# The first cross-attention's opening work placed between the last segments of the self-attention

### Which function is being tuned?

```python
x = x + _L0_attn_ref(_layernorm(x), w_q, w_k, w_v, w_o)
x = x + _L0_xattn_ref(_layernorm(x), ctx_1024, ctx_1024, fside, mask, ...)
# L0_attn: 16 heads of 8; q and k RMS-normalised per head; tanh soft cap at 50;
#   causal softmax; probs @ v; y @ w_o.T
# L0_xattn: 16 heads of 8, 77 context rows a batch
#   q = query @ wq + bq; k = ctx @ wk + bk; v = ctx @ wv + bv
#   attn = softmax(q k^T / sqrt(8) + (1 - mask) * -1e9) * group_prob
#   out = attn @ v @ wo + bo
# after them: a quantised feed-forward, a second attention, a second
#   cross-attention and a mixture of experts, each added to x in the same way
```

### Which lines change?

Each part's engine program becomes a `run(after)`, where `after` holds pieces of the next part. Only the self-attention calls any, in its last three segments (14: `l` absent; 15: `l` and `h` absent; 16: only `p` present); the other parts are wrapped alike and keep their order. The calls are:

- segment 14: statistics and roots of cross quad 0 (DVE, POOL), its normalising (ACT), and the clearing of value buffer 0 (POOL);
- segment 15: statistics and roots of quad 1, context turning, its copy, keys, the four key copies, masks of quad 0, and the turning of the normalised input;
- segment 16: input copy, values, queries of quad 0, and half of the normalising of quad 1.

Then come, before `stage.enter` on PE, ACT and DVE, the scores of quad 0 and the context and keys of quad 1. The loads of quads 0 and 1 are issued once the self-attention has been entered, and the clearing of value buffer 1 comes behind GpSimd's entry. The cross-attention's tiles that the moved pieces write lie behind the self-attention's in SBUF; two PSUM banks change places.

The diff, cut to its core:

```diff
--- before.py
+++ after.py
...
         engine.sem_inc(self.core.entered, 1)
 
+    def last(self, engine, name):
+
+        engine.wait_ge(self.named[name], 1 + UNIT * (self.core.n_batch // QUAD))
+
+    def wait_x(self, engine, n):
+
+        engine.wait_ge(self.x_out, 1 + UNIT * n)
+
     def over(self, engine):
 
         engine.wait_ge(self.x_out, 1 + UNIT * (self.core.n_batch // QUAD))
...
+def segments(engine, n_quads, segment, led=False):
 
 
     fixed = lambda t: Quad(1 + UNIT * t, t % 2)
     n_loops = (n_quads - 4) // 2
-    segment(None, fixed(0), None, fixed(1))
+    if not led:
+        segment(None, fixed(0), None, fixed(1))
...
+        def run(after):
+            stage.enter(dve)
+
+            def segment(c, h, p, l):
+                if l:
+                    statistics(l)
+                elif h:
+                    stage.wait_x(dve, 2)
+                    dve.wait_ge(core.opened, 2)
+                    after["statistics"](0)
+                elif c:
+                    after["statistics"](1)
...
+                if p:
+                    divide(p, 2)
+                    divide(p, 3)
+                if c and not h:
+                    after["masks"](0)
+                elif not c and not h:
+                    after["values"]()
+                if h:
+                    newton(True)
...
+            def segment(c, h, p, l):
+                if p:
+                    for m in range(4):
+                        mask(p, m)
+                if c:
+                    halves(c)
+                    second_rest(c)
+                if l:
+                    ln.rsqrt(pool, l)
+                elif h:
+                    pool.wait_ge(core.opened, 2)
+                    after["roots"](0)
+                elif c:
+                    after["roots"](1)
+                if p:
+                    for m in range(4, NM):
+                        mask(p, m)
+                if p and h and not l:
+                    after["blank"]()
+
...
+                if h:
+                    queries_copy(h, 1)
+                    squares(h)
+                if p:
+                    tanh(p, 7, True)
+                if c:
+                    tanh(c, 0, p)
+                if p:
+                    exp(p, 7)
+                if p and not c:
+                    after["input"]()
+                    after["normalise"](1, (0, 1))
+                if c:
+                    for m in range(1, 4):
+                        tanh(c, m, p)
+                        exp(c, m - 1)
+                    exp(c, 3)
+                    tanh(c, 4, p)
+                    tanh(c, 5, p)
+                if l:
+                    input_copy(l, c)
+                elif h:
+                    act.wait_ge(core.opened, 2)
+                    after["normalise"](0, (0, 1))
+                elif c:
+                    after["context"]()
+                if c:
+                    tanh(c, 6, p)
+                    exp(c, 4)
+                if p:
+                    out_copy(p)
+                if c:
+                    exp(c, 5)
+                if l:
+                    queries_copy(l, 0)
+                elif h:
+                    after["normalise"](0, (2, 3))
+                elif c:
+                    after["keys"]((0, 1))
+                if c:
+                    exp(c, 6)
+                if c and not h:
+                    after["keys"]((2, 3))
+
+            first = Quad(1, 0)
+            input_copy(first, None)
+            queries_copy(first, 0)
...
+                if p:
+                    values(p, 6, True)
+                    values(p, 7, True)
+                if p and not c:
+                    after["values"]()
+                if h:
+                    if c:
+                        pe.wait_ge(sem["kqT"], c.at + UB * 3)
+                    values_in(h)
+                if p:
+                    turn_values(p, 2)
+                if l:
+                    if c:
+                        pe.wait_ge(sem["kqT"], c.at + UNIT)
+                    else:
+                        pe.wait_ge(sem["qk_evac"], l.at)
+                    turn_input(l)
+                elif c and not h:
+                    pe.wait_ge(core.opened, 2)
+                    after["context"]()
+                if p:
+                    turn_values(p, 3)
+                if p and not c:
+                    after["queries"]()
+                if c:
+                    scores(c, 5, p)
+                    scores(c, 6, p)
+                    values(c, 0, p)
+                    values(c, 1, p)
+                    values(c, 2, p)
...
+                if c:
+                    turn_values(c, 0)
+                if l:
+                    queries(l, 0)
+                elif c and not h:
+                    after["keys"]()
+                if p:
+                    project(p)
...
+                    keys(h, 2)
                 elif c:
+                    after["input"]()
...
-def l0_cross(core, psum, before, inp):
+def l0_cross(core, psum, before, inp, late, early):
...
+    core.place(late)
+    score = sb("score", [P, RING, H * NCTX])
+    gated = sb("gated", [P, 2, H * NCTX])
+    pT = sb("pT", [P, 2, J, 4 * P])
+    yT = sb("yT", [P, QUAD * P])
+    v_late = sb("v1", [P, QUAD * H, VW])
+    core.place(early)
...
-    v = pair("v", [P, QUAD * H, VW])
-    score = sb("score", [P, RING, H * NCTX])
-    gated = sb("gated", [P, 2, H * NCTX])
+    v = [sb("v0", [P, QUAD * H, VW]), v_late]
     mx, den, rden = sb("mx", [P, 2, H]), sb("den", [P, 2, H]), sb("rden", [P, 2, H])
-    pT = sb("pT", [P, 2, J, 4 * P])
-    yT = sb("yT", [P, QUAD * P])
-    PV, MISC, TURN, S_BANK = 0, 1, 2, 4
+    PV, MISC, TURN, S_BANK = 1, 0, 2, 4
     heads = lambda ap: ap.rearrange("p (h m) -> p h m", m=NCTX)
...
-    def sync(sp):
+    def sync(sp, quads):
         rows = lambda name, t: inp[name].rearrange("b s d -> s b d")[:, t * QUAD:(t + 1) * QUAD, :]
-        for t in range(N_QUADS):
+        for t in quads:
...
+            before.last(pe, "tanh")
+            scores(first, 0, None)
+            turn_context(second, first)
+            scores(first, 1, None)
+            keys(second)
+            scores(first, 2, None)
+            turn_input(second)
+            stage.enter(pe)
+            segments(pe, N_QUADS, segment, led=True)
+
+        def lead_context():
+            before.last(pe, "kqT")
+            turn_context(first, None)
+
+        return dict(run=run, context=lead_context, keys=lambda: keys(first), input=lambda: turn_input(first),
+                    values=lambda: values_in(first), queries=lambda: queries(first, None))
...
+            queries_copy(first, None)
+            context_copy(second, first)
+            normalise(second, (2, 3))
+            exp(first, 0)
+            stage.enter(act)
+            segments(act, N_QUADS, segment, led=True)
+
+        return dict(run=run, normalise=lambda n, two: normalise(quads[n], two),
+                    context=lambda: context_copy(first, None), keys=lambda two: keys_copy(first, two, None),
+                    input=lambda: input_copy(first, None))
...
+            stage.enter(pool)
+            pool.memset(v[1][:], 0.0).then_inc(sem["blank"], 1)
+            segments(pool, N_QUADS, segment, led=True)
+
+        def blank():
+            pool.memset(v[0][:], 0.0).then_inc(sem["blank"], 1)
+
+        return dict(run=run, roots=lambda n: roots(quads[n], None), blank=blank)
...
+            masks(second, None)
+            before.last(dve, "x_out")
+            maximum(first, 0)
+            subtract(first, 0, None)
+            stage.enter(dve)
+            dve.wait_ge(sem["blank"], 2)
+            segments(dve, N_QUADS, segment, led=True)
+            dve.wait_ge(sem["x_out"], 1 + UNIT * N_QUADS)
+
+        def lead_values():
+            dve.wait_ge(sem["blank"], 1)
+            values_copy(first, None)
+
+        return dict(run=run, statistics=lambda n: statistics(quads[n], None), masks=lambda n: masks(quads[n], None),
+                    values=lead_values)
...
-        core.place(free)
-        x0 = l0_cross(core, psum, a0, inp)
...
         @block.tensor
         def _(pe):
             a0.begin(pe)
-            for stage in (prep, a0, x0, f0, a1, x1, m):
-                stage.tensor(pe)
+            prep.tensor(pe)
+            parts = [stage.tensor(pe) for stage in (a0, x0, f0, a1, x1, m)]
...
             prep.sync(sp)
             a0.follow(sp, x0)
+            x0.sync(sp, range(2))
             x0.follow(sp, f0)
-            x0.sync(sp)
+            x0.sync(sp, range(2, n_batch // QUAD))
```

More of the change, by code:

```diff
@@ L513, in second_rest, with run @@
                 pool.tensor_copy(parts[w][:, :, LO[w][1], :], parts[w][:, :, LO[w][0], :]).then_inc(sem["parts"], UNIT // 2)
[L515 to L530, removed]
+        def run(after):
+            stage.enter(pool)
[18 more added lines that the diff above has]
+                    after["blank"]()
+            ln.rsqrt(pool, Quad(1, 0))
```

(279 more changed lines are left out.)

1229 lines of the change are left out of this document (510 added, 719 removed).

### What does the profiler show before the change?

How to read it: one execution, slowest core, us unless ns; L and a number is a source line. 1 busy time by engine, 2 the same in 40 slices (tenths; PEclk the granted TensorE clock), 3 DMA queues, 4 the chain that set the end, 5 groups by cost and what they waited for, 6 DMA issues and landing times. The chain is left out here.

```text
span 2273.1 us, 50874 instructions
## 1 busy us (share of the span) xinstructions
PE 1814.5 (80%) x16174; PEld 1326.1 (58%) x16174; DVE 1719.4 (76%) x4051; ACT 1493.4 (66%) x2635; POOL 1211.0 (53%) x1170
## 2 busy tenths in 40 slices
PE   3777777599999954545478589999959999999998
PEld 2565555366666641222255467777746777777776
DVE  5899997488889859999778468888856665666653
ACT  1788888477777755555468567777725666666665
POOL 2566666388888866878767358888840000000000
PEclk9999999699999985555589789999989999999999
DMA  5000000111111020000000000000000000000000
GB/s 145 2 1 0 0 0 2 32 24 34 22 22 33 15 95 18 0 0 0 1 1 0 12 10 6 9 6 6 1 1 1 10 9 9 0 9 9 9 9 10
DMA packets 63113, 32.44 MB, mean 14 GB/s; under 512 B 27736, under 2 KB 59568, under 8 KB 63024
## 3 DMA queue, kind: packets, MB, share of 16 engines
q1 hardware_dynamic: 60576, 30.42, 5.1%
q10 hardware_dynamic: 2448, 0.90, 0.2%
HBM read 27.12 MB, written 4.19 MB: 14 GB/s over the span
## 5 line engine op out<-in xcount | busy, mean ns | idle before, releaser
L3203 DVE SCALAR_TENSOR_TENSOR m_z<-psum,bias_col,m_hb 128x304 f32<-128x304 f32 x256 | 134.6, 532 | 145.4 <-ACT m_hb L3048 134.2
L215 POOL TENSOR_SCALAR mln_ve<-mln_mv 128x4 f32<-128x4 f32 x16 | 3.8, 237 | 432.7 <-DVE mln_mv L193 432.7
L3048 ACT ACTIVATE m_hb<-psum,bias_col 128x304 f32<-128x304 f32 x256 | 131.1, 512 | 139.6 <-PE psum L2944 137.6
L2947 PE MATMUL psum<-m_xt,w_gate 128*128 128x304 f32 x512 | 174.4, 422 | 7.6 <-DVE m_z L3203 7.2
L1438 POOL TENSOR_TENSOR x_gated<-x_score,x_gate 128x1232 f32<-128x1232 f32 x64 | 168.8, 2638 | 13.1 <-ACT x_score L1373 11.3
L2944 PE MATMUL psum<-m_xt,w_fc 128*128 128x304 f32 x512 | 174.3, 422 | 0.6 <-ACT m_xt L3040 0.6
L2956 PE MATMUL psum<-m_hid,w_proj 128*128 128x304 f32 x512 | 170.2, 419 | 0.0
L500 POOL TENSOR_SCALAR_AFFINE_SELECT a_prob<-a_prob 128x1024 f32<-128x1024 f32 x128 | 137.6, 1097 | 52.0 <-ACT a_prob L545 51.3
L1380 ACT COPY x_pT<-psum 77x512 f32<-77x512 f32 x256 | 135.8, 581 | 42.9 <-PE psum L1251 41.3
L1445 POOL TENSOR_TENSOR x_gated<-x_gated,x_rden 128x1232 f32<-128x1232 f32 x64 | 143.8, 2247 | 32.8 <-DVE x_rden L1524 27.5
L539 ACT ACTIVATE a_prob<-psum 128x1024 f32<-128x1024 f32 x128 | 129.5, 1030 | 45.5 <-PE psum L649 27.0
(11 more groups left out here) (407 smaller groups left out, 5565.9 us busy)
## 6 DMA issues: line engine op xcount, KB each, us to landing
x_ctx<-in_ctx_dram SPq DMA_DIRECT2D x32, 154.0 KB
x_mask<-in_mask_BxSxS_ik_dram SPq DMA_DIRECT2D x64, 77.0 KB, 2.6
x_resident<-in_x_dram SPq DMA_DIRECT2D x8, 512.0 KB, 7.3
out_dram<-x_resident SPq DMA_DIRECT2D x8, 512.0 KB, 3.2
x_gate<-in_fside_BxSxS_dram SPq DMA_DIRECT2D x16, 154.0 KB, 2.5
w_fc<-in_L_ffn_w_c_fc_dram SPq DMA_DIRECT2D x1, 2048.0 KB, 10.0
w_gate<-in_L_ffn_w_gate_dram SPq DMA_DIRECT2D x1, 2048.0 KB, 15.0
const<-in_const_dram SPq DMA_DIRECT2D x1, 607.0 KB, 7.5
```

The lines of the kernel that those rows point to most:

```text
L2947: pe.matmul(psum[:, 4 + k % 2, 0:N * K], core.w_gate[:, e, f * P:(f + 1) * P], rhs, start=True, stop=True).then_inc(sem["g_ps"], PER_STEP)
L3048: act.activation(hb[:, k % 2, :], psum[:, 2 + k % 2, 0:N * K], ACT.Identity, bias=bias[:, fcb + k:fcb + k + 1]).then_inc(sem["h"], PER_STEP)
L3203: dve.scalar_tensor_tensor(out=z[:, k % 2, :], in0=psum[:, 4 + k % 2, 0:N * K], scalar=bias[:, gb + k:gb + k + 1], in1=hb[:, k % 2, :], op ...
```

### How fast was the old version?

| what | value |
| --- | --- |
| time, median of 3 runs | 2278.32 us (2278.26 to 2285.49) |
| the profiled execution's own time | 2274.95 us |
| its span | 2273.1 us |
| PE busy | 1814.5 us, 80% of the span |
| DVE busy | 1719.4 us, 76% |
| ACT busy | 1493.4 us, 66% |
| POOL busy | 1211.0 us, 53% |
| mean granted TensorE clock | 0.892 of full speed |

### Faster or slower?

Change in run time: -0.73%.

The changed kernel takes 2262.21 us (median of 4 runs, 2259.45 to 2266.97), the kernel before 2279.57 us (median of 4, 2278.26 to 2285.49). The ratio is 0.9927, with a 95% interval of 0.9913 to 0.9942: 13 to 20 us faster.

The account below looks back on a forecast made before the run. The prediction took the kernel to be bound, where the change acts, by the handover from self-attention to cross-attention. 19.3 - 3 - 4 - 1 gave about 11 to 12 us gained, hence 2266 us, range 2260 to 2271.5.

Parts of the forecast that it names:

- 19.3 us of gap: Between the self-attention's last projection (414.46 us) and cross-attention's first score products (433.76): serial input computation; 19.3 us vanish.
- 8 us of toll: Moved work in segments that aren't empty: 3 us on ScalarE, 4 on TensorE, about 1 of copy and handoffs.
- serial computation on idle engines: At the handover, cross-attention computes its first quad's inputs serially on otherwise idle engines, 19.3 us without the steady pipeline.
- the toll on TensorE in the last segment: Values (1.99 us) and query product (2.04) ahead of the last quad's turning and projecting: 4.0 us, plus about 1.
- The toll on ScalarE: Segment 14's normalising (1.65 us) and four key copies (2.10) ahead of the last tanh and exp: 3 us delay.
- The other side: Slower kernel: TensorE at the turned input awaits key copies; crossed waits, half clock, over 25 us, about 2285; chance 0.02.
- GpSimd paces cross-attention: From the first score products GpSimd sets the pace, 18.55 us busy of 20, so an earlier start carries through whole.

### Why was the prediction right in its direction and its mechanism, and too small in the gain?

**The main cause.** Before, 21.9 us lay between the self-attention's last sum and cross-attention's first maximum, a serial chain on idle engines. With the first quad's pieces computed between the self-attention's last segments it is 1.5 us, and the self-attention's last four intervals grew from 69.6 to 74.9 us. Net 15.0 us in the pair of traces, and 15.6 with the changed kernel's second profile, counted without the looped interval; timed, the kernel went from 2279.57 to 2262.21 us, 17.4 us, and 13 to 20 us by the interval. Predicted were 2266 us, within 2260 to 2271.5. The prediction's sum was 19.3 us of gap less 8 us of toll, 11.3; the traces show 20.4 less 4.8 to 5.4.

**Right: the gap goes, and stays gone.** The prediction said that 19.3 us between the last projection and the first score product vanish. They did: the score product starts at 423.81 us, with the projection's modelled end at 423.88. The maximum behind it comes 20.4 us sooner, since from the first score product to it there are now 1.6 us instead of 2.7, at a granted clock of 1.00 instead of 0.50. Nothing gives it back: from the first maximum to cross-attention's first sum it is 43.6 us before and 43.5 after, and from there to its last sum 352.4 before, and 354.7 and 352.4 in the changed kernel's two profiles.

**Right: it was the computed chain, not the loads.** The prediction took the gap for serial computation on idle engines. With only the loads made early, the kernel took the same time as before (ratio 1.0006, 0.9989 to 1.0022), and from the last sum to the first maximum, the handover, it was 21.1 us instead of 21.9. In that kernel one GpSimd operation on 4 columns took 2.92 us while VectorE cleared a buffer. With the clearing given to GpSimd the operation took 0.29 us and the handover 18.5. So early loads are worth 3.4 us of the 20.4, and the moved computation, which can't run without them, 17.0. By cross-attention's first sum only 1.2 of the 3.4 us were left, and that kernel took 0.9987 of the time before (0.9973 to 1.0002), no difference that shows.

**Mis-sized: the toll on TensorE in the last segment.** The prediction put 4 us for the values and query products and 1 for the copy and handoffs. Without any inserted piece the self-attention's last interval is 9.5 us at a granted clock of 1.00 (10.2 in the kernel before, whose last projection took 1.86 us and not 1.16 at a clock of 0.57); with all of them it was 12.7 in one profile of the changed kernel and 13.4 in the other, so the whole toll there is 3.2 to 3.9 us. The last quad's last product with its values stands here with the insertion (the changed kernel's second profile), and then without (only the loads early):

```profile
409.52 0.64 PE L716 MATMUL psum<-a_prob,a_v 128*32 128x128 f32 x16 [1.11 <-POOL a_prob L523]
```

```profile
415.24 0.64 PE L727 MATMUL psum<-a_prob,a_v 128*32 128x128 f32 x16 [1.26 <-POOL a_prob L532]
```

From there to the last sum it is 7.5 us with the insertion (to 417.00), and 5.2 without (to 420.41): 2.3 us for TensorE's part, not 5. The step that was mis-sized was to take the products' durations from the idle gap, 4.0 us for the two at 1.2 GHz. In the last segment the granted clock was 1.00, and they took 1.10 us each; the values product also stood where TensorE would have waited for a copy of VectorE's. What held the clock up isn't shown: it was 1.00 in that interval with nothing inserted too, in the two kernels with early loads, and with only the values and query products taken out of it it was 0.81.

**Mis-sized: the toll on ScalarE.** The prediction put 3 us for the normalising and the key copies. The key copies stand ahead of the last tanh: it starts 0.89 us after the sum before it without them, 1.39 with the four of them cut from 308 to 8 columns, and 1.79 and 2.40 in the changed kernel's two profiles. From the tanh to the last sum it was 10.9 to 11.0 us in the changed kernel's two profiles and with the short copies alike, so the delay goes through to the sum and the copies cost 0.9 to 1.5 us. The normalising cost next to nothing: in two more kernels that have it (with short key copies, and with values and queries behind the last segment), segment 14, where it stands, took 19.74 and 19.75 us, against 19.46 before. ScalarE had stood idle for 5.0 us at 384 to 389 before the change; that the delay fell into that pause is likely and not tested.

**Not foreseen: VectorE and GpSimd get in each other's way.** In the changed kernel's own two profiles segment 14 took 21.57 and 20.99 us. The timeline of the second, VectorE:

```profile
373.71 1.24 DVE L428 SCALAR_TENSOR_TENSOR a_rt<-a_rt,a_ss 128x128 f32<-128x128 f32 x1
374.99 1.06 DVE L429 SCALAR_TENSOR_TENSOR a_rr<-a_rt,a_rr 128x128 f32<-128x128 f32 x1
```

and GpSimd:

```profile
371.53 2.23 POOL L1566 MEMSET x_v<- 128x2560 f32 x1
373.71 2.19 POOL L523 TENSOR_SCALAR_AFFINE_SELECT a_prob<-a_prob 128x1024 f32<-128x1024 f32 x2
```

The inserted clearing held GpSimd from 371.53 for 2.2 us, and the masks behind it fell on two VectorE operations that take 0.29 us alone: 1.7 us more, where segment 14 was 1.5 and 2.1 us longer than before. The Trainium skill, "SBUF — State Buffer", section "Who interferes with whom", says that a VectorE instruction with two SBUF inputs contends with a GpSimd instruction that reads SBUF, not with one that only writes it. The trace agrees: both slow operations read two SBUF inputs and last about as long as one mask (1.09 us), and the clearing, which only writes, slowed none of the three VectorE operations beside it, which take 0.29 to 0.30 us (they start at 371.44, 371.77 and 372.09). It needn't come out so: the kernels with short key copies and with values and queries behind the last segment have the same clearing in the same place, and their segment 14 took 19.74 and 19.75 us. So the clearing alone doesn't decide it, and no run took it away.

**Why the pair of profiles shows 8.2 us and the times 17.** The loop's intervals are 20.9 or 23.2 us long, at nearly the same clock (0.92 and 0.93 in two neighbours), and every long one in seven profiles, 35 of 84, has one VectorE operation at 1.15 or 1.16 us, beside a GpSimd mask, that takes 0.28 alone; no short one has it. That this meeting makes them long is likely and not tested. Of eleven looped intervals 4 were long before, 6 in the changed kernel's first profile and 3 in its second, and the loop took 238.7, 244.2 and 236.4 us. The number changes from execution to execution, whatever the change: the two kernels with only the loads early, whose self-attention is that of before, had 6 and 4. The first profile had drawn badly; the second has a span 17.5 us shorter than that of before, and the changed kernel timed again took 2258.85 us, 0.9924 (0.9899 to 0.9948) of the kernel before.

**The other side did not come.** The prediction's strongest way to a slower kernel was that crossed waits through three segments cost over 25 us. TensorE did wait for the key copies ahead of the turned input, for 0.55 us in the changed kernel's first profile and 1.20 in its second; the self-attention's last four intervals together grew by 5.4 us in the first. That GpSimd paces cross-attention, as the prediction said, is not quite what the profile shows: a quad takes 24.0 to 24.7 us there and GpSimd is busy about 17.4 us of 20; for the sum this made no difference, since the pace stayed the same.

Open: how much slower the kernel is with the values and queries left behind the last segment. That one took 0.9957 of before (0.9938 to 0.9977), and from the last sum of the loop to cross-attention's first maximum it took 2.2 to 2.7 us longer than the changed kernel's two profiles.

### What carries over to other kernels?

Between two pipelined stages measure the time from the last instruction of the one to the first full piece of the next; if it is a serial chain of small pieces on idle engines, most of it can be had by running them in the drain of the first stage, where each engine has pauses, and here about a quarter of it was paid back as a longer drain. Early loads alone are worth little when the computed chain behind them is as long. Don't take the pieces' durations from the idle stretch they come from without asking which clock the new place had: here two products went from 1.99 and 2.04 us to 1.10 each. And look at what a piece on GpSimd pushes onto VectorE. Compare two kernels by more than one profile each: one pair here showed half of the gain.

### What did the runs show of the hardware?

- A VectorE operation with two SBUF inputs of 128 columns took 0.27 to 0.29 us alone and 1.06 to 1.24 us beside a GpSimd mask of 1.09 us. One particular such meeting is in all 35 loop passes of 23.2 us or more and in none of the 49 of 20.9 us, in seven profiles; how many passes have it changes from execution to execution.
- A GpSimd operation on 4 columns took 2.92 us under a VectorE clearing of 2.19 us, and 0.29 us once the clearing was gone. In the kernel before, such operations at the start of and beside the same clearing took 0.23 and 0.20 us, so what decides it stays open.
- Cutting ScalarE copies from 308 to 8 columns brought two of them together from 1.17 to 0.67 us only.
